# Four chained graph-attention layers on eight cores: activations kept feature-major between layers, scores in 32-row tiles over four PSUM banks

## The chip, the cores and the metric

The kernel runs on the 8 cores of one Trainium2 chip. Each core works on 8 of the 64 graphs and the cores don't talk to each other. The metric is the device time in microseconds of the slowest core. PE is the matrix engine, DVE is VectorE, ACT is ScalarE, POOL is GpSimd, SP issues the DMAs.

## The reference

The input is x (64 graphs, 128 nodes, 256 features) and adj (64, 128, 128). Four layers follow one another, all in float32:

```python
# layer 0, 8 heads of 32
q, k, v = (x @ W.T + b  for Wq, Wk, Wv)
attn = softmax(q @ k.T / sqrt(32) + log(clip(adj, 1e-8)))
x = layer_norm(x + (attn @ v) @ Wo.T + bo, gamma, beta)
# layer 1, one head, additive logits
f = x @ fc_w.T + fc_b
l = (f @ q_w + q_b) + (f @ k_w + k_b).T
l = leaky(l + (1 - adj) * -1e9)
x = softmax(l) @ f + x
# layer 2, 8 heads of 32
attn = softmax(Q @ K.T / sqrt(32) + a_i + c_j + b_g + log(adj + 1e-9))
x = attn @ V + x
# layer 3 is as layer 1, with weights of its own
```

## The kernel before

A core's 8 graphs are 4 pairs. An item is a pair in one of the two head-attention layers: items 0 to 3 are layer 0, items 4 to 7 are layer 2. A masked item m is a pair in layer 1 (0 to 3) or layer 3 (4 to 7). A hand-written order runs a loop over t: in step t the engines do the attention of item t, finish item t-1, prepare item t+1, and carry masked item m = t-2 (and the end of m-1). The last step, item 7, and the masked items 5, 6, 7 are written out as a tail. Every engine is a queue in program order; semaphores hold the data dependencies.

Activations live in `X` with a node per partition. Before each layer PE transposes them through PSUM: `pe_transpose_x` for items, `pe_masked_transpose_x` for masked items, four transposes a pair. ScalarE copies the result to a rounded high part (`act_high_x`, `act_masked_high_x`), VectorE subtracts it to get the low part (`dve_low_x`, `dve_masked_low_x`), and projections are the three products high x high, high x low, low x high: 12 matmuls for a pair. In layer 2 the attention output comes out feature-major and is copied and transposed back (`pe_transpose_out`). In layer 0 it gets a high and a low part (`act_out`, `dve_low_out`) and the output projection gives node-major rows, to which the layer norm is applied in three passes (`dve_residual`, `dve_center`, `dve_norm`).

Scores of one graph (`pe_scores`, L393) are four matmuls with a contraction of 64 rows: two heads of keys, masked with zeros (`KBD`, L910), against 64 rows of queries. An fp32 matmul shows as two records in the trace. Scores have two PSUM banks (`SC`), attention transposes two others (`AT`). One VectorE instruction adds the edge terms (L936), one takes the maximum of the heads (L945); ScalarE exponentiates eight heads in two halves (`act_exps`, L702), VectorE takes reciprocals, GpSimd scales (`pool_scale`, L1169), PE transposes the attention (`pe_transpose_att`, L409), ScalarE copies it out (`act_att`, L710), PE attends (`pe_attend`, L427).

Masked items end in `dve_masked_out` (L1059), which multiplies PSUM by the reciprocal of the softmax sum and adds the residual. The masked attend is L560, the masked transposes L542. The values of masked item m (`pe_masked_values`) stand on PE ahead of the queries of item t+1.

Of the kernel before, what the change touches and what calls it, by code (L numbers as in the profile page):

```python
# [24 lines left out]
P = 128  # L25
KT = D // P
HPT = P // DK
HPR = HPT // 2
# [24 lines left out]
C_QKW = C_BCOL + 7 * KT  # L53
# [3 lines left out]
R_GAMMA, R_BETA, R_ADD = 0, 1, 2  # L57
R_ROWS = R_ADD + 4
R_KQ = R_ROWS * D
# [10 lines left out]
def slot_of(h):  # L70

    return h % HPT // HPR * HPT + h // HPT * HPR + h % HPR

# [23 lines left out]
def build(nc, x, adj, weights, fc_rev, smalls, row_consts, out):  # L97
    ctx = ExitStack()
    with ctx:  # L99
# [3 lines left out]
        def sem(name):  # L103
# [9 lines left out]

        w_raw = sb("w_raw", [P, len(W_SLOTS), KT, D])
# [10 lines left out]
        rows = row_all[:, 0:R_KQ].rearrange("p (r d) -> p r d", d=D)  # L125
# [8 lines left out]
        KBD = sb("KBD", [P, KT, HPR, PN])  # L134
        head_mask = sb("head_mask", [P, HPR])
# [10 lines left out]
        oT = sb("oT", [P, KT, PN])  # L146
# [25 lines left out]
        SC = ctx.enter_context(nc.psum_tensor("SC", [P, H, N], FP32))  # L172
        AT = ctx.enter_context(nc.psum_tensor("AT", [P, H, N], FP32))
        bank_a, bank_d = (ctx.enter_context(nc.psum_tensor(f"bank_{n}", [P, 2 * D], FP32)) for n in "ad")
        bank_cb = ctx.enter_context(nc.psum_tensor("bank_cb", [P, 2, 2 * D], FP32))
        bank_c, bank_b = VB = [bank_cb[:, 0, :], bank_cb[:, 1, :]]
        at_banks, sc_banks = ([T[:, part, :].rearrange("p s n -> p (s n)") for part in (slice(0, HALF), slice(HALF, H))]
                              for T in (AT, SC))
        gate_bank = [bank_d, at_banks[0]]
        at_pair = AT[:, :, :].rearrange("p (j s) n -> p j (s n)", j=2)  # L180


        load_x0, load_x, load_adj = sem("load_x0"), sem("load_x"), sem("load_adj")
# [6 lines left out]
        const_set = sem("const_set")  # L190
        mask_zero, mask_set, warm_set = sem("mask_zero"), sem("mask_set"), sem("warm_set")
# [7 lines left out]
        xt_ready, xt_hi, xt_lo = sem("xt_ready"), sem("xt_hi"), sem("xt_lo")  # L199
# [7 lines left out]
        ot_hi, ot_lo, ot_copied = sem("ot_hi"), sem("ot_lo"), sem("ot_copied")  # L207
        out_ready, res_done, st_done, mv_done = sem("out_ready"), sem("res_done"), sem("st_done"), sem("mv_done")
        ve_done, rstd_done, z_done = sem("ve_done"), sem("rstd_done"), sem("z_done")
        x1_done, x3_done, xb_done = sem("x1_done"), sem("x3_done"), sem("xb_done")  # L210


        mxt_ready, mxt_hi, mxt_lo = sem("mxt_ready"), sem("mxt_hi"), sem("mxt_lo")
# [3 lines left out]
        mpt_ready, mpt_done, mpv_ready, mrec_done = (sem(n) for n in ("mpt_ready", "mpt_done", "mpv_ready", "mrec_done"))  # L217
        x24_done, mxb_done = sem("x24_done"), sem("mxb_done")
# [11 lines left out]
        def wait_out_read(eng, g):  # L230

            if g < 0:
                return
            if layer_of(g // 2) == 0:
                eng.wait_ge(ot_lo, g + 1)
            else:
                eng.wait_ge(ot_copied, g - G + 1)

        def query_bank(n):
            return bank_d if n == 0 else bank_b

        def key_bank(n):
            return at_banks[0] if n == 0 else bank_a

        def x_bank(m, j):

            if m == LAST - 1:
                return bank_b
            return at_banks[j] if m == LAST else bank_a

        def prob_bank(m, j):
            if m == LAST:
                return [at_banks[0], bank_a][j]
            return {LAST - 2: bank_c, LAST - 1: bank_b}.get(m, bank_a)

        def value_bank(m, j):  # L260
            return [bank_c, bank_a][j] if m == LAST - 1 else at_banks[j]

        def out_bank(item, j):

            return [sc_banks[1], bank_d][j] if item == LAST else bank_c

        def masked_out_bank(m, j):
            return at_banks[1] if m == LAST - 1 else out_bank(m, j)

        def attend_bank(n, j):  # L270
            return sc_banks[1] if n == LAST and j == 0 else bank_d

        def spread_bank(m, j):
            return {(LAST - 1, 1): bank_b, (LAST, 1): bank_a}.get((m, j), sc_banks[0])
# [36 lines left out]
        def transpose_pair(o, pair, js=BOTH):  # L311
            for k in range(KT):
                for j in js:
                    mm = nc.tensor.transpose(o[:, k * PN + j * N:k * PN + (j + 1) * N],  # L314
                                             X[:, 2 * pair + j, k * P:(k + 1) * P], ident)
            return mm

        def pe_warm(pe, products):


            pe.wait_ge(warm_set, 1)
            for _ in range(products):
                nc.tensor.matmul(AT[:, 0:HALF, :], warm[:, 0:P], warm[:, :], start=True, stop=True)

        def pe_transpose_x(pe, n):
            if n == 0:
                pe.wait_ge(load_small, 16)
                pe.wait_ge(load_x0, 16)
            elif layer_of(n) == 0:
                pe.wait_ge(load_x, 16)  # L330
            else:
                pe.wait_ge(x24_done, 2 * pair_of(n) + 2)
            wait(pe, k_done, n)
            wait(pe, mxt_lo, 2 * (n - MASKED_AFTER))
            transpose_pair(bank_a, pair_of(n)).then_inc(xt_ready, 1)

        def pe_queries(pe, n):
# [7 lines left out]
            if n:  # L345
                wait_edges_read(pe, n - 1)
            by_columns(pe, n, query_bank(n), WQ[layer_of(n)]).then_inc(q_ready, 1)

        def pe_keys(pe, n):
            if n == 0:  # L350
                pe.wait_ge(w_hi_done[WK[0]], 1)
                pe.wait_ge(xt_hi, 1)
            by_columns(pe, n, key_bank(n), WK[layer_of(n)]).then_inc(k_ready, 1)

        def pe_values(pe, n):
# [7 lines left out]
            if n >= 2:  # L363
                if layer_of(n - 2) == 0:
                    pe.wait_ge(res_done, n - 1)
                else:
                    pe.wait_ge(x3_done, 2 * (n - 1 - PAIRS))
            layer = layer_of(n)
            for j in range(2):
                cols = DX if layer else D  # L370
                mm = by_rows(VB[j][:, 0:cols], xT_hi, xT_lo, j, WV[layer], cols)
            mm.then_inc(v_ready, 1)

        def pe_spread_gate(pe, n):
# [919 lines left out]
```

## Time and profile before

| | |
|---|---|
| median of 3 runs | 167.54 us (167.34 to 168.49) |
| profiled execution, span of its slowest core | 173.4 us |
| spans of its eight cores | 169.4 to 173.4 us |
| first instruction of item 1's scores | 31.30 us |
| items 1 to 6 | 31.30 to 143.49 us |
| item 7 and the tail | 143.49 us to the end |
| busy: PE, VectorE, ScalarE, GpSimd | 152.7, 121.5, 111.4, 69.7 us |

The profiled execution is one execution with the profiler on. Its slowest core spans 173.4 us, 5.9 us over the median of the runs, so the median is 0.966 of the span. Shares of busy time are averages over stages. PE's records overlap one another, as matmuls are pipelined: what an instruction costs PE's queue is the distance from its start to the next start. A merged row of the timeline gives its start, its length and how many records it holds.

### The profile page before, as it was taken

What the parts mean: (1) busy time and instruction counts of PE and PEld (TensorE: products, weight loads), DVE (VectorE), ACT (ScalarE), POOL (GpSimd) and SP (SyncE); (2) the same over time, 40 slices, a digit from 0 to 9 for tenths busy, and PEclk for the clock granted to TensorE, in tenths of its full rate; (3) what the DMA queues carried; (4) which work ended last, traced back from release to release, by engine and by line L of the source; (5) the groups of instructions that cost most, each with busy time, mean ns of one, the idle gap of its engine ahead of it and who ended that gap; (6) DMA issues with size and microseconds to landing.
All of it is one profiled execution on the core that took longest, in us unless ns stands there. A gap on an engine that the chain in (4) does not pass through costs nothing. (4 is left out here: it accounts for less than half of the span.)

```text
span 173.4 us, 3428 instructions; the slowest of 8 cores (169.4 to 173.4 us)
## 1 busy us (share of the span) xinstructions
PE 152.7 (88%) x1132; PEld 125.9 (73%) x1132; DVE 121.5 (70%) x238; ACT 111.4 (64%) x400; POOL 69.7 (40%) x77
## 2 busy tenths in 40 slices
PE   6992599999976999979996999699999999977983
PEld 1781588779954799749974799469976996766761
DVE  0542454795779549987889868977756876968774
ACT  2427509996653875739583696619874987895760
POOL 1035013894378044524362144523452335367300
PEclk9997559885885588888888888888888888888887
DMA  5999710000000000000000000000000000100005
GB/s 134 224 326 260 235 53 0 0 2 6 0 0 0 4 0 0 0 0 6 0 2 0 4 2 0 0 4 2 0 4 0 0 0 4 60 4 4 0 0 181
DMA packets 4369, 6.59 MB, mean 38 GB/s; under 512 B 256, under 2 KB 3456, under 8 KB 4224
## 3 DMA queue, kind: packets, MB, share of 16 engines
q1 hardware_dynamic: 4208, 6.29, 12.3%
q8 instruction: 9, 0.15, 0.3%
q10 hardware_dynamic: 144, 0.08, 0.3%
q14 instruction: 8, 0.07, 0.1%
HBM read 5.32 MB, written 1.05 MB: 37 GB/s over the span
## 5 line engine op out<-in xcount | busy, mean ns | idle before, releaser
L1169 POOL TENSOR_TENSOR att<-att,rsum 128x512 f32<-128x512 f32 (+1 forms) x32 | 34.1, 1064 | 55.9 <-DVE rsum L953 55.9
L702 ACT ACTIVATE att<-att,negmax 128x128 f32<-128x128 f32 x128 | 49.8, 396 | 2.1 <-DVE negmax L945 2.1
L710 ACT COPY attT<-AT 128x1024 f32<-128x1024 f32 x16 | 16.2, 1011 | 15.4 <-PE AT L409 15.4
L702 ACT ACTIVATION_READ_ACCUMULATOR att<-att,negmax 128x1 f32 x128 | 24.8, 193 | 0.0
L393 PE MATMUL SC<-KBD,QT 64*128 64x256 f32 x128 | 22.8, 484 | 0.5 <-DVE att L936 0.4
L409 PE MATMUL AT<-small,att 128*128 128x128 f32 x128 | 19.8, 307 | 1.8 <-POOL att L1169 1.7
L945 DVE TENSOR_REDUCE negmax<-att 128x8 f32<-128x1024 f32 (+1 forms) x17 | 19.5, 1149 | 0.0
L409 PEld LDWEIGHTS AT<-small,att 128*128 128x128 f32 x128 | 16.8, 156 | 3.5 <-POOL att L1169 3.4
L393 PEld LDWEIGHTS SC<-KBD,QT 64*128 64x128 f32 x128 | 13.7, 227 | 5.1 <-issue 3.9
L314 PE MATMUL bank_a<-small,X 128*128 128x128 f32 x56 | 11.5, 343 | 6.6 <-DMA X<-in_x 3.2
L1191 POOL TENSOR_TENSOR X<-X,row_all 128x512 f32<-128x512 f32 (+1 forms) x9 | 10.3, 1150 | 16.4 <-PE bank_a L314 13.4
L314 PEld LDWEIGHTS bank_a<-small,X 128*128 128x128 f32 x56 | 8.1, 173 | 11.4 <-issue 3.0
L936 DVE TENSOR_TENSOR att<-SC,log_adj 128x1024 f32<-128x1024 f32 x8 | 9.7, 1216 | 6.1 <-ACT log_adj L765 4.5
L953 DVE RECIPROCAL rsum<-asum 128x4 f32<-128x4 f32 x32 | 5.5, 173 | 10.1 <-ACT att L702 9.9
L427 PE MATMUL bank_d<-attT,V 128*32 128x128 f32 x240 | 11.4, 317 | 0.1
L1184 POOL TENSOR_TENSOR X<-X,row_all 128x512 f32<-128x512 f32 x8 | 11.3, 1419 | 0.0
L910 DVE SCALAR_TENSOR_TENSOR KBD<-bank_a,small,head_mask 128x512 f32<-128x512 f32 x14 | 9.7, 736 | 1.7 <-PE bank_a L297 1.7
L681 ACT ACTIVATE QT<-bank_cb,bq 128x256 f32<-128x256 f32 x14 | 5.8, 471 | 7.7 <-PE bank_cb L297 7.7
L673 ACT CAST xT_hi<-bank_a 128x512 fp32r<-128x512 f32 x8 | 4.7, 585 | 9.0 <-PE bank_a L314 9.0
L560 PE MATMUL bank_cb<-VX,probT 128*128 128x256 f32 x24 | 7.5, 444 | 3.0 <-DVE edge_b L922 3.0
L279 PE MATMUL bank_cb<-w_hi,xT_hi 128*128 128x256 f32 (+1 forms) x32 | 10.1, 317 | 0.0
L936 DVE TENSOR_TENSOR att<-SC,edge_b 128x1024 f32<-128x1024 f32 x8 | 9.7, 1214 | 0.0
(182 smaller groups left out, 375.5 us busy)
## 6 DMA issues: line engine op xcount, KB each, us to landing
w_raw<-in_weights SPq DMA_DIRECT2D x1, 1280.0 KB, 15.7
w_raw<-in_weights SPq DMA_DIRECT2D x4, 256.0 KB, 5.8
row_all<-in_rows SPq DMA_DIRECT2D x1, 770.5 KB, 12.2
X<-in_x SPq DMA_DIRECT2D x1, 768.0 KB, 12.3
out<-X SPq DMA_DIRECT2D x3, 256.0 KB, 2.2
ADJ<-in_adj SPq DMA_DIRECT2D x1, 512.0 KB, 8.6
fc_raw<-in_fc_rev SPq DMA_DIRECT2D x1, 512.0 KB, 11.4
X<-in_x SPq DMA_DIRECT2D x1, 256.0 KB, 3.9
```

Source lines behind the costliest of these rows:

```text
L279: nc.tensor.matmul(o, l_hi, r_hi, start=start, stop=False)
L314: mm = nc.tensor.transpose(o[:, k * PN + j * N:k * PN + (j + 1) * N], X[:, 2 * pair + j, k * P:(k + 1) * P], ident)
L393: mm = nc.tensor.matmul(SC[:, at:at + HPR, :], QT[feats, m, part], KBD[feats, m, :, part], start=True, stop=True)
L409: mm = nc.tensor.transpose(AT[:, s, :], att[:, j, s, :], ident)
L427: mm = nc.tensor.matmul(attend_bank(n, j)[r * DK:(r + 1) * DK, j * D + m * N:j * D + (m + 1) * N], V[:, n % 2, j, h * DK:(h + 1) * DK], at ...
L702: ins = nc.scalar.activation(att[:, j, s, :], att[:, j, s, :], ACT.Exp, bias=negmax[:, j, s:s + 1], accum_out=asum[:, j, s:s + 1])
L710: nc.scalar.copy(attT[:, j, :, :], AT[:, :, :]).then_inc(at_done, 1)
L936: nc.vector.tensor_tensor(att[:, j, :, :], SC[:, :, :], edges.unsqueeze(1).broadcast_to([P, H, N]), ALU.add).then_inc(sum_done, 1)
L945: nc.vector.tensor_reduce(negmax[:, j, heads], att[:, j, heads, :], AX.X, ALU.max, negate=True)\
L1169: nc.gpsimd.tensor_tensor(att[:, j, part, :], att[:, j, part, :], rsum[:, j, part].unsqueeze(2).broadcast_to([P, part.stop - part.start, N ...
L1184: nc.gpsimd.tensor_tensor(xp, xp, row.unsqueeze(1).broadcast_to([P, 2, D]), ALU.add).then_inc(xb_done, 1)
L1191: nc.gpsimd.tensor_tensor(xp, xp, row.unsqueeze(1).broadcast_to([P, len(js), D]), ALU.add)\
```

## The change

Activations are kept feature-major, in five new SBUF tensors x0T to x4T. x comes in twice, transposed by the host (`x_t`, loaded first) and node-major (`X`, loaded last, for the residual of layer 0); the output leaves feature-major and the host transposes it. What follows from it:

- `pe_transpose_x`, `pe_masked_transpose_x` for layer 3, and `pe_transpose_out` go. For layer 1 `pe_transpose_x1` stays, with `dve_scale_x1`, which applies gamma and beta as per-partition columns on the way out of PSUM. `dve_center` and `dve_norm` become one pass.
- The high parts are made from SBUF. The low parts move from VectorE to GpSimd (`pool_low_x`, `pool_masked_low_x`), the former behind the first scale of the item.
- The masked attend yields features in rows, so the division by the softmax sum moves ahead of the masked transposes (`dve_masked_norm`), and the attend is four matmuls of 128 columns for two of 256. `dve_masked_out` and `dve_add_out` add bias columns and residuals; GpSimd's bias additions for layers 1 to 3 go.
- Scores are eight matmuls of 32 rows, row group r into PSUM bank r. Keys are no longer masked or doubled (`KF`). The attention transposes use two of these four banks, so the second scores of an item wait for the copy of the attention of the item before, and attention transposes wait for edge adds.
- The orders of all engines change with it. On PE the attend of the item before stands ahead of the second scores, and the masked values stand behind the queries and the output projection. On VectorE the second low output stands ahead of the second edge add. On ScalarE, when item t+1 is of layer 2, its high copy stands behind the first exponentials. The tail is written anew.

The core of the diff:

```diff
         def pe_scores(pe, n, j):
             wait(pe, sum_done, g)
+            wait(pe, at_done, g - 1)
...
-                for half in range(2):
-                    feats = slice(half * HPR * DK, (half + 1) * HPR * DK)
-                    at = half * HPT + m * HPR
-                    mm = nc.tensor.matmul(SC[:, at:at + HPR, :], QT[feats, m, part], KBD[feats, m, :, part],
+                for r in range(HPT):
+                    feats = slice(r * DK, (r + 1) * DK)
+                    mm = nc.tensor.matmul(bank[:, r, m * N:(m + 1) * N], QT[feats, m, part], KF[feats, m, part],
...
         def pe_transpose_att(pe, n, j):
+            pe.wait_ge(sum_done, min(g + 2, 2 * ITEMS))
...
         def pe_masked_transpose(pe, m, js):
-            pe.wait_ge(mexp_done, upto(m, js))
+            pe.wait_ge(mnorm_done, upto(m, js))
...
+        def dve_masked_norm(dve, m, js):
+            nc.vector.reciprocal(prec[:, b, part], psum1[:, b, part]).then_inc(mrec_done, len(js))
+            dve.wait_ge(mrec_done, upto(m, js))
+            for j in js:
+                nc.vector.tensor_scalar(prob[:, b, j, :], prob[:, b, j, :], prec[:, b, j:j + 1], None, ALU.mult)
...
+        def dve_scale_x1(dve, m):
+            for k in range(KT):
+                ins = nc.vector.tensor_scalar(x1T[:, m, k, :], bank_a[:, k * PN:(k + 1) * PN],
+                                              bcol[:, B_GAMMA, k:k + 1], bcol[:, B_BETA, k:k + 1], ALU.mult, ALU.add)
...
+        def pool_low_x(pool, n):
+            pool.wait_ge(xt_hi, n + 1)
+            src = (x2T if layer_of(n) else x0T)[:, pair_of(n), :, :]
+            nc.gpsimd.tensor_tensor(xT_lo[:, :, :], src, xT_hi[:, :, :].bitcast(FP32), ALU.subtract).then_inc(xt_lo, 1)
```

The orders of a loop step on PE and VectorE after the change, with gates and first-item exceptions left out:

```python
# PE
scores(t, 0); spread_gate(t); masked_transpose(m-1); transpose_att(t-1, 1); masked_attend(m-1)
transpose_x1(m)  # layer 1
attend(t-1, 1); scores(t, 1); queries(t+1)
project_out(t-1)  # layer 0
masked_values(m); keys(t+1); masked_spread(m); transpose_att(t, 0); values(t+1); attend(t, 0)
# VectorE (low_out, residual, norm if item t-1 is of layer 0, add_out if not)
edge_bias(t); add_edges(t, 0); low_out(t-1, 0); masked_norm(m-1); head_max(t, 0); scale_x1(m); masked_out(m-1)
low_out(t-1, 1); add_edges(t, 1); reciprocals(t, 0, 0); head_max(t, 1); reciprocals(t, 0, 1)
residual(t-1) or add_out(t-1); keys(t+1); reciprocals(t, 1, 0); masked_logits(m); reciprocals(t, 1, 1); norm(t-1)
# GpSimd
masked_low_x(m); scale(t, 0, 0); low_x(t+1); scale(t, 0, 1); inverse_std(t-1); scale(t, 1, 0); scale(t, 1, 1)
# ScalarE
values(t); masked_exps(m-1); out(t-1, 0); masked_probs(m-1); att(t-1, 1); masked_high_x(m)
high_x(t+1) if layer 0; exps(t, 0, 0); high_x(t+1) if layer 2; out(t-1, 1); exps(t, 0, 1)
masked_values(m); queries(t+1); exps(t, 1, 0); att(t, 0); exps(t, 1, 1)
```

## Rows read from the trace of the kernel before

**Rows 1.** The page, busy time of an engine, its share, instructions:
```profile
...
PE 152.7 (88%) x1132; PEld 125.9 (73%) x1132; DVE 121.5 (70%) x238; ACT 111.4 (64%) x400; POOL 69.7 (40%) x77
```

**Rows 2.** Windows, one per item (1 to 6, start of 7): length, busy, PEclk, DMA:
```profile
...
31.30:48.46 17.16, 17.00 (x146) 14.93 (x145) 12.44 (x26) 13.87 (x46) 11.02 (x11) 0.75 0.01 2
48.46:69.32 20.86, 18.43 (x138) 15.32 (x134) 15.81 (x27) 12.17 (x45) 10.54 (x10) 0.71 0.00 1
69.32:88.06 18.74, 17.33 (x145) 14.95 (x141) 15.95 (x30) 12.87 (x50) 7.88 (x8) 0.81 0.01 1
88.06:107.77 19.71, 17.93 (x147) 15.17 (x143) 16.57 (x32) 12.93 (x51) 7.90 (x8) 0.81 0.01 2
107.77:126.55 18.78, 16.84 (x138) 14.08 (x134) 15.08 (x26) 12.91 (x51) 6.98 (x6) 0.81 0.01 2
126.55:143.49 16.94, 16.61 (x139) 14.09 (x135) 11.85 (x22) 12.93 (x51) 6.67 (x6) 0.81 0.00 0
143.49:153.60 10.11, 9.16 (x72) 6.99 (x68) 8.15 (x17) 8.24 (x35) 5.25 (x5) 0.81 0.09 29
```

**Rows 3.** Timeline of PE, item 6: start us, merged length, instruction:
```profile
...
126.55 1.34 PE L393 MATMUL SC<-KBD,QT 64*128 64x256 f32 x8
127.83 0.49 PE L378 MATMUL bank_cb<-small,node_b 128*128 128x128 f32 x2
128.30 0.49 PE L542 MATMUL bank_a<-small,prob 128*128 128x128 f32 x2
...
129.67 1.23 PE L560 MATMUL bank_cb<-VX,probT 128*128 128x256 f32 x4
130.72 0.70 PE L314 MATMUL bank_a<-small,X 128*128 128x128 f32 x4
131.35 1.34 PE L393 MATMUL SC<-KBD,QT 64*128 64x256 f32 x8
...
136.07 0.70 PE L297 MATMUL bank_cb<-xT_hi,w_hi 128*128 128x256 f32 x4
...
137.66 0.70 PE L453 MATMUL bank_cb<-small,oT 128*128 128x128 f32 x4
...
142.82 0.74 PE L427 MATMUL bank_d<-attT,V 128*32 128x128 f32 x16
```

**Rows 4.** Groups by line and shape, whole span:
```profile
...
L702 ACT ACTIVATE att<-att,negmax 128x128 f32<-128x128 f32 x128 | 49.8, 396 | 2.1 <-DVE negmax L945 2.1
L1169 POOL TENSOR_TENSOR att<-att,rsum 128x512 f32<-128x512 f32 x31 | 33.2, 1071 | 55.4 <-DVE rsum L953 55.4
...
L945 DVE TENSOR_REDUCE negmax<-att 128x8 f32<-128x1024 f32 x15 | 18.2, 1212 | 0.0
...
L710 ACT COPY attT<-AT 128x1024 f32<-128x1024 f32 x16 | 16.2, 1011 | 15.4 <-PE AT L409 15.4
...
L314 PE MATMUL bank_a<-small,X 128*128 128x128 f32 x56 | 11.5, 343 | 6.6 <-DMA X<-in_x 3.2 <-DVE X L994 1.7 <-DVE mxT_lo L1009 1.6
...
L936 DVE TENSOR_TENSOR att<-SC,edge_b 128x1024 f32<-128x1024 f32 x8 | 9.7, 1214 | 0.0
...
L1175 POOL TENSOR_TENSOR w_lo<-w_raw,w_hi 128x512 fp32r<-128x512 f32 x5 | 6.2, 1256 | 0.2 <-ACT w_hi L668 0.2
```

**Rows 5.** Timelines of ScalarE and of VectorE, item 6:
```profile
...
126.89 0.58 ACT L691 COPY V<-bank_cb 128x512 f32<-128x512 f32 x1
...
134.40 0.69 DVE L901 TENSOR_TENSOR xT_lo<-bank_a,xT_hi 128x512 fp32r<-128x512 f32 x1 [0.40 <-ACT xT_hi L673]
```

**Rows 6.** Timeline of PE, items 2 and 5, idle before in brackets:
```profile
...
53.40 1.12 PE L314 MATMUL bank_a<-small,X 128*128 128x128 f32 x4 [1.73 <-DVE X L994]
54.62 2.08 PE L393 MATMUL SC<-KBD,QT 64*128 64x256 f32 x8
...
112.66 0.52 PE L560 MATMUL bank_cb<-VX,probT 128*128 128x256 f32 x1 [1.60 <-DVE edge_b L922]
```

**Rows 7.** The chain that ended last, its last output:
```profile
...
170.23 0.09 DVE X L1059
```

More of the change, by code:

```diff
@@ L94, in span, with build @@
     return slice(js[0] * width, (js[-1] + 1) * width)
-def build(nc, x, adj, weights, fc_rev, smalls, row_consts, out):
+def build(nc, x, x_t, adj, weights, fc_rev, smalls, row_consts, out):
     ctx = ExitStack()
@@ L168, in build @@
         prec = sb("prec", [P, 2, 2])
[L172 to L183, printed above, removed]
+        bank = ctx.enter_context(nc.psum_tensor("bank", [P, 2 * HPT, 2 * D], FP32))
+        A, B, C, E = range(HPT, 2 * HPT)
+        bank_a, bank_c, bank_e = bank[:, A, :], bank[:, C, :], bank[:, E, :]
+        scores = bank[:, 0:HPT, 0:KT * N]
+        at_banks = bank[:, HPT - 2:HPT, :]
+        load_xt0, load_xt, load_x, load_adj = sem("load_xt0"), sem("load_xt"), sem("load_x"), sem("load_adj")
         load_w = [sem(f"load_w_{s}") for s in W_SLOTS[:EARLY_W]]
@@ L309, in by_columns @@
             return mm
[L311 to L316, printed above, removed]
         def pe_warm(pe, products):
@@ L322, in pe_warm @@
             for _ in range(products):
[L323 to L335, printed above, removed]
+                nc.tensor.matmul(bank[:, 0, :], warm[:, 0:P], warm[:, :], start=True, stop=True)
         def pe_queries(pe, n):
@@ L735, in act_masked_values @@
             act.wait_ge(gate_const_done, f + 1)
[L736 to L742 removed]
+            first = value_bank(m, js[0])
+            part, src = slice(js[0], js[-1] + 1), bank[:, first:first + len(js), :]
+            nc.scalar.copy(VX[:, m % 3, part, 0:D + 1], src[:, :, 0:D + 1])
+            nc.scalar.activation(VX[:, m % 3, part, D + 1:DX], src[:, :, D + 1:DX], ACT.Identity,
+                                 bias=gate_const[:, f:f + 1]).then_inc(vx_done, len(js))
         def act_masked_exps(act, m, js):
@@ new lines, in dve_scale_x1 @@
+        def dve_scale_x1(dve, m):
+            dve.wait_ge(x1t_ready, m + 1)
+            for k in range(KT):
+                ins = nc.vector.tensor_scalar(x1T[:, m, k, :], bank_a[:, k * PN:(k + 1) * PN],
+                                              bcol[:, B_GAMMA, k:k + 1], bcol[:, B_BETA, k:k + 1], ALU.mult, ALU.add)
+            ins.then_inc(x1t_done, 1)
+        def dve_add_out(dve, n, js):
+            dve.wait_ge(pv_ready, upto(n, js))
+            cols = span(js, N)
+            for k in range(KT):
+                ins = nc.vector.scalar_tensor_tensor(x3T[:, pair_of(n), k, cols],
+                                                     attend_bank(n, js[0])[:, k * PN + cols.start:k * PN + cols.stop],
+                                                     bcol[:, B_V2, k:k + 1], x2T[:, pair_of(n), k, cols], ALU.add, ALU.add)
+            ins.then_inc(x3t_done, len(js))
@@ L1250, in _ @@
             sp.dma_start(w_raw[:, EARLY_W:], weights[:, EARLY_W:]).then_inc(load_rest, 16)
-            for first, last in ((0, 2), (2, 4), (4, 6), (6, 7), (7, 8)):
-                sp.wait_ge(x24_done, G + last)
-                sp.dma_start(out[first:last].rearrange("g p d -> p g d"), X[:, first:last, :]).then_inc(stored, 16)
-            sp.wait_ge(stored, 16 * 5)
+            sp.dma_start(X[:, :, :], x).then_inc(load_x, 16)
+            for p in range(PAIRS - 1):
+                sp.wait_ge(x24t_done, 2 * (PAIRS + p + 1))
+                sp.dma_start(out[:, p], x4T[:, p, :, :]).then_inc(stored, 16)
+            for j in range(2):
+                sp.wait_ge(x24t_done, 2 * LAST + j + 1)
+                part = slice(j * N, (j + 1) * N)
+                sp.dma_start(out[:, PAIRS - 1, :, part], x4T[:, PAIRS - 1, :, part]).then_inc(stored, 16)
+            sp.wait_ge(stored, 16 * (PAIRS + 1))
 def kernel(**inputs):
```

620 lines of the change are left out of this document (258 added, 362 removed).

## The prediction

> **What bounds the kernel now.** I read the busy shares first: PE is busy 152.7 of 173.4 us [rows 1]. An average hides stages, so I cut the span at the start of each item's first scores. Items 1 to 6 take 17.2, 20.9, 18.7, 19.7, 18.8 and 16.9 us, and PE is busy for all but 0.2 to 2.4 us of each [rows 2]. In item 6, the purest, PE's groups follow one another with almost no hole [rows 3]. So today every instruction taken from PE is worth its slot, as long as what PE waits for stays early. It does: the first scores start at 126.55, the masked transposes 1.75 us later, the second scores 4.8 us after the first, and the low half of the features for the queries is ready at 135.1, 8.5 us in, while the query matmuls start at 136.07, 9.5 us in [rows 3, 5]. Everything VectorE, ScalarE and GpSimd do has some 1 to 3 us of slack, not more. The change touches just these orders.
>
> **What comes off PE.** Slots are read start to start. A round of four feature transposes takes 0.63 us (130.72 to 131.35) [rows 3]. Of the 16 rounds (64 instructions, 56 in the first form and 8 in others [rows 4]) 12 go; the four rounds for x1 stay. The 16 transposes of attention outputs in the last four items also go, four more rounds. 16 x 0.63 = 10.1 us. Scores of one graph take 1.28 us now (126.55 to 127.83) [rows 3]. After, there are 16 records of 128 columns for 8 of 256, spread over four row groups. No row shows that form. The nearest is the attend group, 16 records of 128 columns over four column groups, 0.67 us (142.82 to 143.49) [rows 2, 3]; with no overlap it is 2.1 us, as the masked attend's records of 256 columns over the whole array take 1.05 us for four, 0.26 each, so 0.13 for 128 columns [rows 3]. I take 0.8, near the attend row, since both spread one stream over four groups; ends 0.67 and 2.1. That is 16 x 0.48 = 7.7 us less. PE work falls by about 18 us.
>
> What four groups give is also ruled on elsewhere. The Trainium skill (TensorEngine Tiling (Array Packing), Theoretical Speedup) promises up to 4 times for contractions of 32, against up to 2 times for 64; by it the scores fall to half of 1.28. The skill (TensorE: Matmul & The Clock Gate, LDWEIGHTS) also says that the load of 32 rows costs as much as that of 128, as columns set its time; by it the doubled count of 128-column loads speaks for the dear end. That is rival three below.
>
> **What the change makes PE wait for.** I walk item 6 with the new orders, in us from its first scores, durations from rows: exponentials of half a graph 4 x 0.39 = 1.55, attention copy 1.0, edge add 1.2, head maximum 1.2, GpSimd scale 1.05 [rows 4], high copy 0.6 by the copy of V, which has its size [rows 5]. GpSimd's low part is new for features; its nearest row is the same subtraction on weights, 1.2 [rows 4]; on VectorE it took 0.69 [rows 5].
>
> 1. ScalarE's copy of V ends at 1.4 (0.9 in the row, 0.5 later because ScalarE ends the item before later) [rows 5]. PE spreads the gate to 1.8, VectorE makes edge biases to 2.5, adds edges to 3.7.
> 2. New: probabilities are normalised by a reciprocal and two 128x128 multiplications before they are transposed, queued on VectorE behind the edge add. No row has that form; bounds 0.3 (two reciprocal-sized operations) and 1.2 (an edge add), I take 0.6: 4.3. The masked transposes leave PE at 4.4, not at 1.75, and all behind them waits: attention transposes to 5.75, masked attend (same passes, 1.05) to 6.85, attention copy to 7.0.
> 3. New: the second scores share banks with the attention transposes, so they need that copy, and PE has the attend ahead of them. They run 7.7 to 8.5, before 4.8 to 6.1. Edge add to 9.9, reciprocal 10.1.
> 4. ScalarE: masked high copy to 7.55, exponentials to 9.15, then the features' high copy to 9.75. Queries' first eight matmuls run 9.85 to 10.9.
> 5. New: GpSimd makes the low part behind its first scale, which waits for that reciprocal: scale 10.2 to 11.25, low part to 12.45. The last four query matmuls wait for it, 12.55 to 13.1. Before, queries ended at 11.1.
> 6. New: the masked values come behind the queries. From 13.1 PE has masked values 1.7, keys 1.6, spread 0.3, attention transposes 1.0, values 1.7, attend 0.7 = 7.0 us of matmuls (twelve to a projection, as the queries' twelve, 136.07 to 137.66, at 0.133) [rows 3]. The item ends at 20.1, before 16.9: +3.2.
>
> The VectorE savings (unmasked keys, one-pass norm, no PSUM low parts) and lighter scores lie beside these waits and pay nothing here; the cheaper second scores are in the walk.
>
> Items 1 to 4 are worse, as the item before them is of layer 0. VectorE now takes the low part of its second attention output before the second edge add, and that operand's high part leaves ScalarE only behind the exponentials of this item. Both parts have half the size of the feature parts, so I take 0.35 and 0.4 for them, from 0.58 and 0.69 [rows 5]. In item 3: masked norm done 3.3, second scores done 7.9, x1 transposed 6.45, scaled 7.4, its high copy 8.0, exponentials 9.55, high copy for item 4 at 10.1, attention output 10.45, its low part 10.9, edge add 12.05, reciprocal 12.2, scale 13.35, low part 14.5, queries end 15.15. Behind that stand output projection 1.6 and the same 7.0: 23.7, before 18.7, +5.0. Item 4 adds edge biases ahead (0.9 more) and gets 24.7, +5.0. Item 5, without the projection but with x1 scaling, 20.6, +1.8. Item 2 gets 21.3, +0.4 (the kernel before loses time there for its own reasons, to a late norm); item 1 gets 18.9, +1.7.
>
> Start: features come transposed by DMA, but the first scores wait for weights and item 0 for the gate matmuls and their DMA, so only one cheaper scores group, 0.7 us, is gained. The added 1 MB of row-major x is the last load and is wanted an item later; the constants shrink from 770 KB. I cost this at nothing, with 2 us on either side for another order of landing.
>
> Tail: from 143.49 to the last output at 170.3 are 26.8 us [rows 2, 7]. After, by the same walk: second scores end 8.3, masked values 5 end 10.4, masked values 6 need a low part that GpSimd makes behind a scale, 13.2 to 15.0; their copy stands on ScalarE behind both exponential halves and another exponential, 16.6; the spread behind that copy holds the attention transposes until 17.0 to 18.0. Attend 20.0, masked attend 5 21.1, second attention transposes 22.1, copy 23.3, exponentials 6 24.1, norm 24.7, last attend 25.8, last x3 26.7, high and low part 27.5, values 28.9, their copy 29.7, logits 31.2, exponentials and norm 32.05, transposes, copies, two attends and the last add 35.1. +8.3.
>
> **Sum.** 1.7 + 0.4 + 5.0 + 5.0 + 1.8 + 3.2 + 8.3 - 0.7 = +24.7 us. PE would idle two or three times in an item, 2 to 3 us each. After a hole of 1.73 us in item 2, following one of 0.59, the clock fell: transposes took 1.12 where the same row has 0.70, scores 2.08 where it has 1.34, for about 6 us in all; at a factor of 1.6 that is 2.4 us dearer [rows 3, 6]. After the 1.60 us hole of item 5 it stayed at 0.81 of full speed [rows 2, 6]. Item 2 pays already. I add two such falls on the path, 4.8 (ends 0 and 12). 173.4 + 29.5 = 202.9. The median of the runs, 167.54, is 0.966 of the profiled span; 167.54 + 0.966 x 29.5 = 196.0 us.
>
> **Rivals.**
> - PE stays the bound: the waits of steps 2 to 5 are shorter than I make them and the 17.8 us of PE work turn into time, with some 1.8 us of today's holes in items 4 and 5: 167.54 - 0.966 x 19.6 = 148.6. For it, PE is 88% busy today; against, the queue orders leave the second scores no earlier than the attention copy in any item. It decides if the low part is ready within some 9 us of an item's start. Chance 0.14; a partial form of it (most waits hidden, 155 to 165) 0.04.
> - The loop slows but the tail doesn't, as its five transposing groups go and its order is new: 167.54 + 0.966 x 16.4 = 183, without clock loss. 0.18.
> - The scores don't get cheaper, at 1.3 to 2.1 each: the second of each item is on the path, so 8 x 0.5 to 8 x 1.3, 200 to 206. 0.13. The 32-row tiling then does nothing it says.
> - Gains and waits cancel within 1%: 0.03.
>
> My forecast, waits in loop and tail and some cold clock, has 0.48, with 188 to 205 for itself. Faster is 0.14 + 0.04 = 0.18, the same 0.03, slower 0.79; about 1% is what a measurement of this kernel can tell from none. The range: 207 at the top, for dear scores or more falls of the clock; the bottom, 165, leaves out PE as the bound, 0.18 in all.
>
> **What would show it.** PE busy share under 75%, and in each of items 3 to 6 three holes: before the masked transposes (released by VectorE's probabilities), before the queries (ScalarE's high part) and inside them (GpSimd's low part). The low part would start 10 us or later into an item. Scores at 0.67 to 0.9 us a graph show step one; more than 1.28 refutes it. Item 3 longer than item 6 by 3 us or more shows the low-output order. If the low part starts earlier than 9 us, or PE shows no hole over 1 us, the walk is wrong and the time falls towards 150.

## The result and the profile after

The changed kernel takes 212.58 us (212.05 to 213.39, four runs) against 167.73 us (167.34 to 168.49) for the kernel before: 1.266 times, with an interval of 1.258 to 1.273. The forecast said slower, at 196.0, with 207 as its top. The time is 16.6 us above the one and 5.6 above the other. On all eight cores some executions of several of these kernels are a few per cent longer, with the cores of one die at a lower granted clock than the other's; the medians below are of all executions, and leaving out the longer ones moves none by more than 0.5 us, except where the table says so.

TensorE's busy time falls from 152.7 to 143.4 us while the span grows by 36.9 us (the profiled execution before was itself a long one, as is shown further down). The page of the changed kernel, busy times as in [rows 1], and below them the granted clock in tenths over 40 slices:

```profile
PE 143.4 (68%) x1226; PEld 127.3 (61%) x1226; DVE 107.8 (51%) x241; ACT 109.5 (52%) x393; POOL 71.5 (34%) x74
...
PEclk9998885589976988559979599696988587979996
```

The windows of the changed kernel answer to [rows 2]: start to item 1, items 1 to 6, and item 7 with the tail. Columns: length, busy time of PE, PEld, DVE, ACT and POOL, PEclk, DMA share, GB/s.

```profile
0.00:27.60 27.60, 19.46 (x135) 16.62 (x135) 11.84 (x23) 15.76 (x48) 10.25 (x16) 0.94 0.68 208
27.60:47.77 20.17, 17.50 (x156) 15.82 (x156) 11.27 (x24) 12.18 (x39) 11.44 (x11) 0.66 0.01 2
47.77:71.82 24.05, 15.59 (x151) 14.25 (x147) 12.02 (x24) 11.47 (x44) 11.18 (x11) 0.86 0.00 1
71.82:99.38 27.56, 18.90 (x161) 17.34 (x157) 13.82 (x31) 12.84 (x51) 8.87 (x9) 0.75 0.00 1
99.38:127.19 27.81, 18.13 (x162) 16.57 (x158) 14.34 (x33) 12.88 (x51) 8.86 (x9) 0.82 0.01 2
127.19:150.39 23.20, 16.09 (x151) 14.51 (x147) 12.81 (x28) 12.38 (x50) 6.71 (x6) 0.85 0.00 1
150.39:172.74 22.35, 16.65 (x146) 14.84 (x142) 10.93 (x25) 12.59 (x49) 6.61 (x6) 0.77 0.00 1
172.74:210.30 37.56, 21.05 (x192) 17.36 (x188) 20.79 (x58) 19.44 (x74) 7.55 (x7) 0.87 0.09 29
```

Before, TensorE had at most 2.4 us without work in an item. Now it has 2.7 us in item 1, 8.5 in item 2, 8.7 in item 3, 9.7 in item 4, 7.1 in item 5 and 5.7 in item 6. The six items grew from 112.2 to 145.1 us.

The timeline of TensorE in item 6 of the changed kernel shows where, beside [rows 3]. In brackets stand the idle time ahead of a row and what ended it:

```profile
151.83 0.43 PE L340 MATMUL bank<-small,node_b 128*128 128x128 f32 x2 [0.72 <-ACT V L620]
154.69 0.44 PE L488 MATMUL bank<-small,prob 128*128 128x128 f32 x2 [2.42 <-DVE prob L955]
...
155.87 1.92 PE L504 MATMUL bank<-probT,VX 128*128 128x128 f32 x8
157.71 1.08 PE L389 MATMUL bank<-attT,V 128*32 128x128 f32 x16
158.73 0.93 PE L356 MATMUL bank<-KF,QT 32*128 32x128 f32 x16
159.75 0.74 PE L277 MATMUL bank<-xT_hi,w_hi 128*128 128x256 f32 x4
...
163.44 1.22 PE L277 MATMUL bank<-xT_lo,w_hi 128*128 128x256 f32 x4 [2.47 <-POOL xT_lo L1070]
164.46 0.42 PE L259 MATMUL bank<-w_hi,mxT_hi 128*128 128x258 f32 x1
164.67 0.42 PE L260 MATMUL bank<-w_lo,mxT_hi 128*128 128x258 f32 x1
```

There are two long holes, one ahead of the masked transposes (L488) and one inside the queries (L277). The masked values behind the second hole step by 0.21 us from 164.46 on, where a step is 0.12 at the clock's high level (below). From 163.44 to about 170.8 TensorE has work without a pause and does it at the low level. A record of some 256 columns at 0.21 us is the 1.2 GHz level, at 0.12 the 2.4 GHz level. The two holes are 4.9 us long; what the low level costs this item is read from the control, below.

Item 3 has all three holes that the prediction named:

```profile
76.37 0.44 PE L488 MATMUL bank<-small,prob 128*128 128x128 f32 x2 [3.82 <-DVE prob L955]
...
84.49 1.19 PE L277 MATMUL bank<-xT_hi,w_hi 128*128 128x256 f32 x4 [2.66 <-issue]
...
88.61 1.22 PE L277 MATMUL bank<-xT_lo,w_hi 128*128 128x256 f32 x4 [2.07 <-POOL xT_lo L1070]
```

The profile names no releaser for the second of them; ScalarE's high part (L602) ended at 84.28, 0.2 us ahead of it.

GpSimd has the low part (L1070) behind the scale (L1057), as the prediction read from the order:

```profile
161.12 1.04 POOL L1057 TENSOR_TENSOR att<-att,rsum 128x512 f32<-128x512 f32 x1 [2.07 <-DVE rsum L865]
162.12 1.26 POOL L1070 TENSOR_TENSOR xT_lo<-x2T,xT_hi 128x512 fp32r<-128x512 f32 x1
```

### The profile page after: what moved, and what is told of

The parts are those of the page before. It is cut to its first block and busy times, and to the rows that moved or that the text cites. A ratio compares the mean times of both kernels' runs of the same rounds, so it can differ in the third digit from the quotient of the medians.

```text
span 210.3 us, 3543 instructions; the slowest of 8 cores (207.3 to 210.3 us)
## 1 busy us (share of the span) xinstructions
PE 143.4 (68%) x1226; PEld 127.3 (61%) x1226; DVE 107.8 (51%) x241; ACT 109.5 (52%) x393; POOL 71.5 (34%) x74
## 5 line engine op out<-in xcount | busy, mean ns | idle before, releaser
L1057 POOL TENSOR_TENSOR att<-att,rsum 128x512 f32<-128x512 f32 (+1 forms) x32 | 33.9, 1063 | 49.9 <-DVE rsum L865 49.9
L639 ACT COPY attT<-bank 128x1024 f32<-128x1024 f32 x16 | 16.2, 1014 | 15.7 <-PE bank L368 15.7
L277 PE MATMUL bank<-xT_lo,w_hi 128*128 128x256 f32 x64 | 14.7, 368 | 13.1 <-POOL xT_lo L1070 13.1
L368 PE MATMUL bank<-small,att 128*128 128x128 f32 x128 | 20.5, 313 | 4.3 <-issue 4.3
L277 PE MATMUL bank<-xT_hi,w_hi 128*128 128x256 f32 x64 | 13.7, 346 | 13.0 <-ACT xT_hi L602 5.5
L277 PEld LDWEIGHTS bank<-xT_lo,w_hi 128*128 128x128 f32 x64 | 12.4, 268 | 14.2 <-POOL xT_lo L1070 14.2
L368 PEld LDWEIGHTS bank<-small,att 128*128 128x128 f32 x128 | 17.7, 164 | 4.8 <-issue 4.7
L277 PEld LDWEIGHTS bank<-xT_hi,w_hi 128*128 128x128 f32 x64 | 11.3, 243 | 15.0 <-ACT xT_hi L602 6.4
L857 DVE TENSOR_REDUCE negmax<-att 128x8 f32<-128x1024 f32 (+1 forms) x17 | 19.5, 1152 | 0.0
L488 PE MATMUL bank<-small,prob 128*128 128x128 f32 x16 | 4.3, 345 | 18.8 <-DVE prob L955 18.8
L488 PEld LDWEIGHTS bank<-small,prob 128*128 128x128 f32 x16 | 1.9, 157 | 20.4 <-DVE prob L955 20.4
L259 PE MATMUL bank<-w_hi,mxT_hi 128*128 128x258 f32 x32 | 12.4, 387 | 2.1 <-issue 2.1
L356 PE MATMUL bank<-KF,QT 32*128 32x128 f32 x256 | 12.3, 309 | 1.2 <-ACT attT L639 1.2
L504 PE MATMUL bank<-probT,VX 128*128 128x128 f32 x64 | 12.3, 351 | 0.7 <-ACT probT L684 0.7
L277 PE MATMUL bank<-xT_hi,w_lo 128*128 128x256 f32 x64 | 12.7, 331 | 0.0
## 6 DMA issues: line engine op xcount, KB each, us to landing
fc_raw<-in_fc_rev SPq DMA_DIRECT2D x1, 512.0 KB, 11.7
```

The source lines that it names most:

```text
L259: nc.tensor.matmul(o, l_hi, r_hi, start=start, stop=False)
L277: return nc.tensor.matmul(o[:, m * PN:(m + 1) * PN], weight[:, w, k, m * P:(m + 1) * P], features[:, k, :], start=start, stop=stop)
L356: mm = nc.tensor.matmul(bank[:, r, m * N:(m + 1) * N], QT[feats, m, part], KF[feats, m, part], start=True, stop=True)
L368: mm = nc.tensor.transpose(at_banks[:, s // HALF, s % HALF * N:(s % HALF + 1) * N], att[:, j, s, :], ident)
L488: mm = nc.tensor.transpose(bank[:, prob_bank(m, j), j * N:(j + 1) * N], prob[:, m % 2, j, :], ident)
L504: mm = nc.tensor.matmul(bank[:, masked_out_bank(m, j), k * PN + j * N:k * PN + (j + 1) * N], VX[:, m % 3, j, k * P:(k + 1) * P], probT[:, ...
```

## The experiments

The first four edits ran on one chip, where the kernel before took 170.5 to 176.8 us, the control and the other three on another, where it took 168.8 to 175.7. The experiments are compared with the changed kernel, which took 212.58 us on the chip of the result and 212.27 on that of the control; it was not run on the chip of the first four. Item lengths are read between first scores, as in [rows 2]; "3 to 6" is the sum of those four items on the slowest core of the profiled execution.

| kernel | us (its runs) | items 1, 2 | 3, 4, 5, 6 | 3 to 6 | item 7 to the end |
|---|---|---|---|---|---|
| changed, first chip | 212.58 (212.05 to 213.39) | 20.2, 24.0 | 27.6, 27.8, 23.2, 22.4 | 100.9 | 37.6 |
| changed, again | 212.27 (211.97 to 213.0) | 20.5, 23.8 | 27.2, 29.1, 23.4, 18.7 | 98.4 | 41.4 |
| dummies in the holes | 202.89 (201.72 to 203.88) | 23.4, 22.8 | 23.6, 24.1, 20.7, 18.8 | 87.1 | 38.9 |
| low part first | 199.69 (198.12 to 200.79) | 19.0, 19.8 | 24.1, 25.7, 22.3, 18.4 | 90.4 | 42.3 |
| masked values first | 204.23 (204.07 to 212.43) | 19.2, 22.9 | 26.5, 25.1, 21.8, 18.1 | 91.5 | 41.0 |
| three orders | 194.92 (194.45 to 197.98) | 19.3, 21.9 | 20.8, 21.3, 21.8, 18.0 | 82.0 | 42.3 |
| three orders, dummies | 205.3 (204.39 to 207.32) | 22.2, 25.2 | 23.9, 24.7, 22.6, 19.9 | 91.1 | 36.1 |
| scores unshared | 208.69 (208.56 to 209.79) | 19.4, 23.0 | 27.2, 27.4, 23.1, 20.2 | 97.9 | 39.2 |
| old loop orders | 172.05, 172.12; the two longer ones 176.66, 176.76 | 16.9, 18.6 | 19.8, 19.5, 16.7, 15.1 | 71.2 | 42.5 |
| before (first profile, a span of 173.4) | 167.54 (167.34 to 168.49) | 17.2, 20.9 | 18.7, 19.7, 18.8, 16.9 | 74.2 | 29.9 |

**The control.** The changed kernel, unchanged.

> The changed kernel again, unedited, on the chip of this set of runs, as the base that the other edits are read against. By every theory its ratio to the kernel before is that measured first, 1.266, within 1.25 to 1.28.

It repeats the time, and item 6 on its slowest core is a find by itself. The code is the same, yet the item takes 18.65 us instead of 22.35. Its window and its timeline:

```profile
150.57:169.22 18.65, 12.59 (x147) 11.03 (x143) 10.65 (x23) 12.23 (x49) 6.62 (x6) 1.00 0.00 1
```

```profile
154.82 0.44 PE L488 MATMUL bank<-small,prob 128*128 128x128 f32 x2 [2.42 <-DVE prob L955]
...
155.97 1.06 PE L504 MATMUL bank<-probT,VX 128*128 128x128 f32 x8
157.33 0.65 PE L389 MATMUL bank<-attT,V 128*32 128x128 f32 x16 [0.30 <-ACT attT L639]
...
159.81 0.75 PE L277 MATMUL bank<-xT_hi,w_hi 128*128 128x256 f32 x4 [1.18 <-ACT xT_hi L602]
...
162.40 0.74 PE L277 MATMUL bank<-xT_lo,w_hi 128*128 128x256 f32 x4 [1.38 <-POOL xT_lo L1070]
162.99 0.28 PE L259 MATMUL bank<-w_hi,mxT_hi 128*128 128x258 f32 x1
163.10 0.28 PE L260 MATMUL bank<-w_lo,mxT_hi 128*128 128x258 f32 x1
```

The first hole is 2.42 us in both. Here the clock stayed at 1.00 behind it. The masked attend steps 1.06 us where the other core has 1.84 (155.87 to 157.71). The second scores come 7.3 us into the item instead of 8.3, the last query group 11.8 instead of 13.1, and from the masked values to the next scores it is 6.23 us (162.99 to 169.22) for 8.28 (164.46 to 172.74). So one item costs 3.7 us more when the clock falls in it, and the same first hole lets it fall on one core and not on another. The other cores of the two profiled executions say the same: of 16, twelve took 22.3 or 22.4 us for item 6 at a granted clock of 0.77, three took 19.9 at 0.91, and this one 18.7 at 1.00. The Trainium skill (TensorE: Matmul & The Clock Gate, Part 1) says that the number of slow matmuls at the start of one kernel differs from run to run. Here it differs inside the loop too, from core to core, as these clocks show.

The hole of 1.18 us ahead of the queries is the third one of the prediction. Where the second scores came a microsecond later, it was gone.

**Dummies in the holes.** In items 3 to 6, 22 bf16 products of zeros go into the holes, results unread: eight ahead of the masked transposes, six ahead of the queries, eight ahead of their last four. Items 1 and 2 have no masked transposes and get fourteen. They keep TensorE at work and change no order.

```diff
+        def pe_fill(pe, b, products):
+            for _ in range(products):
+                nc.tensor.matmul(bank[:, b, :], warm[:, 0:P], warm[:, :], start=True, stop=True)
...
                 if exists(m - 1):
+                    pe_fill(pe, A, 8)
                     pe_masked_transpose(pe, m - 1, BOTH)
```

> The changed kernel with dummy bf16 products of zeros put into PE's three holes of each item (8 ahead of the masked transposes, 6 ahead of the queries, 8 ahead of the queries' last four), so that PE doesn't idle; no dependency is changed. Theory: the 16 us by which items 1 to 6 exceed my walk are cold matmuls after each hole, so keeping PE busy gives back 10 to 16 us: 197 to 203 us. Rival: the waits themselves are longer than walked and the clock is only a by-product: 209 to 214 us, or more where the dummies outlast a hole.

202.89 us: 9.4 us less time for more instructions, as the theory of the clock said. The windows of items 1 to 6:

```profile
28.39:51.78 23.39, 20.47 (x169) 16.32 (x170) 11.24 (x24) 12.18 (x39) 11.43 (x11) 0.71 0.00 1
51.78:74.59 22.81, 19.34 (x163) 15.75 (x161) 12.03 (x24) 11.48 (x44) 11.16 (x11) 0.78 0.00 1
74.59:98.15 23.56, 18.58 (x181) 14.54 (x179) 13.82 (x31) 12.83 (x51) 8.87 (x9) 1.00 0.01 2
98.15:122.23 24.08, 19.05 (x183) 14.78 (x181) 14.35 (x33) 12.89 (x52) 8.88 (x9) 1.00 0.00 1
122.23:142.93 20.70, 17.32 (x170) 13.42 (x168) 12.79 (x28) 12.37 (x50) 6.71 (x6) 1.00 0.01 2
142.93:161.71 18.78, 16.75 (x167) 13.05 (x165) 10.68 (x24) 12.26 (x50) 6.62 (x6) 1.00 0.00 1
```

In items 3 to 6 the clock is 1.00 throughout and they sum to 87.1 us, against 98.4 and 100.9 without dummies. The walk of the prediction gives them 23.7 + 24.7 + 20.6 + 20.1 = 89.1. With the clock held up, the walk is right within 2 us, though its matmuls were priced from rows at 0.81. The waits alone make the items as long as forecast; the low clock adds 11 to 14 us to these four.

On this core items 1 and 2 stayed at 0.71 and 0.78, and item 1 is 3 us longer than without dummies. Single other cores of the same execution had it higher there: core 1 took 18.1 us for item 1 at 0.91, core 4 took 21.3 for item 2 at 1.00. The walk has 18.9 and 21.3, and the changed kernel took 20.2 at 0.66 and 24.0 at 0.86. So in items 1 and 2 too the excess over the walk, 4 us, is of the size of what the clock takes. Why the dummies left it low on most cores there isn't shown.

**Single orders.** The low part of the queries' features ahead of GpSimd's scale:

```diff
-                pool_scale(pool, t, 0, 0)
                 if t:
                     pool_low_x(pool, t + 1)
+                pool_scale(pool, t, 0, 0)
```

> The changed kernel with one order undone: GpSimd makes the features' low part ahead of the item's first scale instead of behind it. Theory of the chain (second edge add, reciprocal, scale, low part, last query matmuls): 3 us in items 2, 3 and 4, 1 to 2 us in items 5 and 6, 8 to 12 us in all: 201 to 205 us. Rival, that only PE's clock matters and the holes are slack: 211 to 214 us.

199.69 us, 12.6 less and better than its range. In item 6 of it (first scores at 138.26) the low part starts 10.2 us in instead of 11.7, and the hole inside the queries goes from 2.47 to 0.16 us:

```profile
148.47 1.29 POOL L1070 TENSOR_TENSOR xT_lo<-x2T,xT_hi 128x512 fp32r<-128x512 f32 x1 [0.72 <-ACT xT_hi L602]
```

```profile
149.81 0.74 PE L277 MATMUL bank<-xT_lo,w_hi 128*128 128x256 f32 x4 [0.16 <-POOL xT_lo L1070]
150.39 0.28 PE L259 MATMUL bank<-w_hi,mxT_hi 128*128 128x258 f32 x1
150.51 0.28 PE L260 MATMUL bank<-w_lo,mxT_hi 128*128 128x258 f32 x1
```

Behind it the masked values step by 0.12 us, not 0.21. One hole less takes its own length away, and the slow stretch behind it is gone too.

The masked values ahead of the queries, so that work which is ready covers the wait:

```diff
+                if exists(m):
+                    pe_masked_values(pe, m, BOTH)
                 pe_queries(pe, t + 1)
                 if exists(t - 1) and layer_of(t - 1) == 0:
                     pe_project_out(pe, t - 1)
-                if exists(m):
-                    pe_masked_values(pe, m, BOTH)
```

> The changed kernel with one order undone: the masked values stand on PE ahead of the queries, as before the change, and so fill the hole in front of the queries' low part. Theory: 1.7 us (2.4 where cold) of work moves into the hole in each of five items, and ScalarE gets its values earlier: 8 to 12 us less, 201 to 205 us. Rival, that the masked values' own wait for the second edge add just moves the hole ahead: within 2 us of 212.6.

204.23 us, 8.0 less and within its range.

**Three orders together.** Both edits, and VectorE's second low output behind the second edge add and the first reciprocal.

```diff
+                dve_add_edges(dve, t, 1)
+                dve_reciprocals(dve, t, 0, 0)
                 if exists(t - 1) and layer_of(t - 1) == 0:
                     dve_low_out(dve, t - 1, 1)
-                dve_add_edges(dve, t, 1)
-                dve_reciprocals(dve, t, 0, 0)
```

> The changed kernel with three orders undone together: low part ahead of the scale, second low output behind the second edge add, masked values ahead of the queries. Theory, that the three orders are most of the loss in the loop: 20 to 27 us less, 186 to 193 us. If the holes overlap so that one order hides another, 194 to 200. Rival, that the shared banks and the norm ahead of the masked transposes are the loss: over 203 us.

194.92 us, 17.4 less, in the range given for holes that overlap. The two orders alone sum to 20.6: both cover the same hole. Items 3 and 4, those with the low output of layer 0, gain most (27.2 and 29.1 to 20.8 and 21.3). The low output's order was not run alone.

**Three orders with dummies.**

> The three orders undone as in the run before, which gave 1.12 of the kernel before, and PE's holes filled with dummy products of zeros as in the first run. Theory of two separate causes, holes and a cold clock in what follows them: another 6 to 10 us, 1.06 to 1.09. Rival, that with the orders undone the holes are too short to let the clock fall: 1.11 to 1.14, as the dummies then only delay.

205.3 us, 10.4 slower than without the dummies, which neither theory expected, though the clock was higher (0.92 to 1.00 in items 3 to 6). Each item grew by 0.8 to 3.4 us. The timelines show where. In item 3 the dummies stand on the path:

```profile
87.12 2.77 PE L302 MATMUL bank<-warm 128*128 128x512 bf16 x6
89.33 1.38 PE L277 MATMUL bank<-xT_hi,w_hi 128*128 128x256 f32 x4
...
91.03 1.90 PE L302 MATMUL bank<-warm 128*128 128x512 bf16 x8
92.58 0.82 PE L277 MATMUL bank<-xT_lo,w_hi 128*128 128x256 f32 x4
```

They take 2.21 and 1.55 us of TensorE's queue. Without them the three query groups of that item follow one another at 81.77, 82.24 and 82.71 us: the new orders had left no hole there, and the item grew by 3.0. What the remaining falls of the clock cost with the three orders, this run can't tell.

**Scores unshared.** The scores go back to 64-row matmuls with masked keys in two banks of their own, and the attention transposes to two others. All orders stay as changed. The waits that the sharing made are gone, all but that of the last transposes for the last edge add.

```diff
-            wait(pe, at_done, g - 1)
...
-                for r in range(HPT):
-                    feats = slice(r * DK, (r + 1) * DK)
-                    mm = nc.tensor.matmul(bank[:, r, m * N:(m + 1) * N], QT[feats, m, part], KF[feats, m, part],
+                for half in range(2):
+                    feats = slice(half * HPR * DK, (half + 1) * HPR * DK)
+                    o = bank[:, half, m * HPR * N:(m + 1) * HPR * N].rearrange("p (s n) -> p s n", s=HPR)
+                    mm = nc.tensor.matmul(o, QT[feats, m, part], KBD[feats, m, :, part], start=True, stop=True)
```

> The changed kernel with the scores alone undone: 64-row form with masked, doubled keys over two banks, attention transposes with two banks of their own, so the second scores wait for no attention copy and the attention transposes for no edge add. All orders stay as changed. Theory: PE's queue has the attend, and with it that same copy, ahead of the second scores anyway, so unsharing frees nothing and the scores get dearer by 0.6 us each, half of them on the path: 0 to 7 us slower than the changed kernel, 1.26 to 1.31 of the kernel before. Rival, that the shared banks are what costs: 1.20 or less.

208.69 us, 3.6 less, where no gain was expected. Neither theory fits. The scores got dearer (1.14 merged for 0.73) and the time still fell. The second scores came as late as before (9.3, 9.6, 9.4, 8.4 us into items 3 to 6; 9.3, 9.9, 9.5, 8.3 in the changed kernel). So the shared banks don't hold them: they stand behind the masked transposes, the masked attend and the attend. Items 3 to 5 are as long as on most cores of the changed kernel (27.2, 27.4, 23.1). What fell is item 2 (23.0, where the changed kernel has 23.8 to 24.9) and item 6, which took 20.2 or 20.3 us at 0.92 on all eight cores. So much of the gain lies where the clock stood higher; why it did isn't shown.

**Old loop orders.** The three orders, scores unshared, and three places put back as before: attention transposes ahead of the masked transposes, second scores ahead of the attend, and VectorE's norm of the probabilities ahead of the first edge add. Feature-major activations, GpSimd's low parts, the norm ahead of the transposes and the new tail stay.

```diff
-                if exists(m - 1):
-                    pe_masked_transpose(pe, m - 1, BOTH)
                 if t == 1:
                     pe_attend(pe, 0, 0)
                 if exists(t - 1):
                     pe_transpose_att(pe, t - 1, 1)
+                if exists(m - 1):
+                    pe_masked_transpose(pe, m - 1, BOTH)
...
+                if exists(t):
+                    pe_scores(pe, t, 1)
                 if exists(t - 1):
                     pe_attend(pe, t - 1, 1)
-                if exists(t):
-                    pe_scores(pe, t, 1)
...
+                if exists(m - 1):
+                    dve_masked_norm(dve, m - 1, BOTH)
                 dve_add_edges(dve, t, 0)
```

> Feature-major activations with the scores and banks of the kernel before and near its orders: the three orders undone, the second scores ahead of the attend, the attention transposes ahead of the masked ones, the norm of the probabilities ahead of the first edge add; the tail stays as changed. Theory: items 1 to 6 come down to 16.5 to 19 us each, near the kernel before, and what remains is the changed tail, 8 us longer: 1.02 to 1.07. If feature-major activations cost by themselves (low parts on GpSimd, norm ahead of the transposes) in any order: 1.10 or more. If they pay once the orders are right: under 1.00.

172.05 and 172.12 us, where the kernel before took 169.13 on that chip: about 1.02, in its range. Of the 45 us some 40 are gone, with the activations still feature-major. Its profiled execution took longer (176.8, and 174.9 on the slowest core), so its absolute times are high. Item 6, and item 7 with the tail:

```profile
117.32:132.41 15.09, 13.28 (x131) 11.22 (x127) 11.12 (x24) 12.51 (x48) 6.66 (x6) 1.00 0.00 1
132.41:174.90 42.49, 27.32 (x176) 21.93 (x172) 21.39 (x59) 19.43 (x74) 7.56 (x7) 0.72 0.07 26
```

Item 7 starts at 132.41 us, before at 143.49 [rows 2], and the rest takes 42.5 for 29.9. Of the 11.1 us gained up to there, 5.5 lie ahead of item 1, which starts at 25.78 instead of 31.30. The loops can't be compared by these lengths, as the clock is 0.90 to 1.00 here and 0.71 to 0.81 in [rows 2]. At 1.00 in both, item 1 takes 15.4 us here (core 6) and 14.5 in the kernel before (its core 4). So it isn't shown that the loop is shorter than before. The tail is longer, and in part by the clock: on core 6 it took 36.1 us at 0.91. In item 6 the second scores run 5.0 us in, and no hole is over 1 us:

```profile
119.35 1.09 PE L371 MATMUL bank<-small,att 128*128 128x128 f32 x8 [0.37 <-POOL att L1062]
...
121.22 1.16 PE L507 MATMUL bank<-probT,VX 128*128 128x128 f32 x8 [0.51 <-ACT probT L687]
122.31 1.13 PE L359 MATMUL bank<-KBD,QT 64*128 64x256 f32 x8
123.37 0.64 PE L392 MATMUL bank<-attT,V 128*32 128x128 f32 x16
124.86 0.36 PE L262 MATMUL bank<-w_hi,mxT_hi 128*128 128x258 f32 x1 [0.84 <-DVE att L852]
```

In its tail the waits are the masked chain's, and the clock is at 0.72 with them:

```profile
136.49 0.44 PE L491 MATMUL bank<-small,prob 128*128 128x128 f32 x2 [2.42 <-DVE prob L960]
...
149.39 0.69 PE L476 MATMUL bank<-small,VX 128*128 128x128 f32 x2 [1.05 <-ACT VX L670]
149.87 1.91 PE L371 MATMUL bank<-small,att 128*128 128x128 f32 x8
...
160.38 0.44 PE L491 MATMUL bank<-small,prob 128*128 128x128 f32 x2 [2.65 <-DVE prob L960]
```

The attention transposes of the last item start at 149.87, behind a spread that waits for ScalarE's copy of the values. No tail in another order was run, and no version here is shown to beat the kernel before.

## Why the prediction was wrong, step by step

- **The bound and the direction: right.** TensorE lost work and gained waits. Of the signs named ahead, PE's share is 68% (under 75 was said) and item 3 is 5.2 us longer than item 6 (3 or more). The three holes stand in item 3 (3.82, 2.66 and 2.07 us) and in the control's item 6 (2.42, 1.18, 1.38). Item 6 of the first profile has two of them, as ScalarE's high part was ready when its second scores ended.
- **Scores: right.** 0.8 was taken; at full clock a graph's 16 records merge to 0.73 us and step by about 0.72, and the 64-row form steps 1.06 (122.31 to 123.37 above). At the same clock a graph's scores are 0.34 us cheaper, not 0.48, and fall to 0.68 of the 64-row form, not to the half that the prediction quotes. The rival of dear scores fell.
- **Steps 1 to 5 in item 6: right.** Measured (forecast): spread 1.44 (1.5), masked transposes 4.30 (4.4), second scores 8.34 (7.7), queries 9.36 (9.85), GpSimd's scale 10.7 (10.2), low part 11.7 (11.25), last query group 13.05 (12.55). The closeness of the later ones is in part luck: on the control's core, at a clock of 1.00, the second scores stand at 7.33, the scale at 9.5, the last query group at 11.8, and the item ends at 18.65 where the walk has 20.1.
- **Step 3, its cause: half.** It put the late second scores on the shared banks and on the attend ahead of them. Unsharing left them as late. With the three old places together they came 5.0 us into item 6; which of the three did it isn't shown.
- **Items 3 and 4: a wait left out, and made up for.** The walk left out that VectorE's layer norm of the item before (L901, 1.45 us) stands in its queue ahead of the first edge add. In item 3 it begins 1.0 us in, and the masked transposes come at 4.55, where 3.4 was walked. At a clock of 1.00, with the dummies, the two items still took 23.6 and 24.1 us for 23.7 and 24.7 walked, so other steps of the walk were too long by as much.

The timeline of VectorE there:

```profile
72.81 1.45 DVE L901 TENSOR_SCALAR X<-yres,mv,rstd 128x256 f32<-128x256 f32 x2
74.18 1.21 DVE L846 TENSOR_TENSOR att<-bank,log_adj 128x1024 f32<-128x1024 f32 x1
```

- **The rivals: none held.** TensorE as the bound would have needed the low part within 9 us, and it came after 11.7. The tail did slow down, against the rival that let it off.
- **Tail: right as a sum, but the clock moves it.** 35.1 us to the last output is 38.2 to the end of the span (3.1 lie between); measured are 37.6 at a clock of 0.87 and, in the control, 41.4 at 0.76. The start gave 3.0 us more than walked (27.6 for 30.6).
- **The clock: the step that failed.** "I add two such falls on the path, 4.8." In the first profile every item had one at least. Items 3 to 6 are 11 to 14 us longer than with the clock held at 1.00, and the loop is 15.8 us above the walk in all. Of these 15.8 us, 11.8 lie in items 3 to 6 and 4.0 in items 1 and 2. The upper end given for the term, 12, was near for items 3 to 6; the value taken was not, though its own rows had items at 0.71 and 0.75 [rows 2].
- **The scale from profile to median: the second step that failed.** The sum was 202.9 us of span, and 0.966 made 196.0 of it, since the profiled execution before was 5.9 us longer than the median. The changed kernel's median is 2.3 us longer than its span, so 6.9 + 2.3 = 9.2 us of the miss lie here. In each execution on record with the spans of its cores, the time is 1.7 to 1.9 us above the slowest span (212.18 for 210.3 here). By that the profiled execution before, with 173.4 of span, is one of about 175.2 us, an estimate, for a median of 167.5. Its cores have granted clocks of 0.80 to 0.84, those of the execution of 169.13 us on the control's chip 0.93 to 0.95. The factor carried the length of a long execution over to the changed kernel, whose waits have lengths of their own (norms, copies, scales) and were as long as in the rows before: one exponential 397 ns on the mean for 396, one scale 1063 for 1071 [rows 4]. The other 7.4 us are 15.8 of loop, less 3.0 of start, 0.6 of tail and the 4.8 that were allowed: 16.6 together.

Open are why the clock stayed low in items 1 and 2 with dummies, the low output's order alone, the late norm alone, and the 32-row scores in the old orders: the old places were only run together with the unshared scores and the three orders.

## What to carry to other kernels

Work taken off the busiest engine pays only if what it waits for moves up with it: put the new waits behind work that is ready, and give the operand that another engine waits for the first place in its queue. When a walk finds a hole of 1 to 3 us on TensorE in each pass of a loop, price it with the low clock behind it, in every pass, and keep both ends in the range. When a change turns a busy engine into a chain of waits, the walked length is the forecast of the new span: take it as it is, and add only what lies outside a span. First see whether the profiled execution is a typical one: put its slowest span, and here 1.7 to 1.9 us, beside the median.

## What the runs showed of the hardware

- Fp32 scores of 32 rows over four row groups and four banks step 0.72 us a graph at a clock of 1.00 (in the run with dummies, 130.11 to 130.99 less a pause of 0.16), against 1.06 for the 64-row form with half the records (122.31 to 123.37, above). That is 1.5 times, and over 16 graphs 5.4 us of TensorE's time.
- The kernel before stands at 0.81 in items 3 to 6 on all eight cores, with at most 1.9 us of TensorE's time free in an item [rows 2]. Four items with dummies, and the control's item 6, stand at 1.00. Four query matmuls step 0.53 us in the kernel before (136.07 to 136.60) and 0.47 in the control's item 6 (164.44 to 164.91), so they are 1.13 times as long at 0.81 as at 1.00. Its item 1 took 14.5 us at 1.00 (core 4), 16.1 at 0.81 (core 1) and 17.2 at 0.75 (core 2). The Trainium skill (TensorE: Matmul & The Clock Gate, Seeing it yourself) states a limit at 13/16 of the clock, 0.81, once three cores of a die run dense matmuls; the granted clock in the rows agrees with the number. No run here varied the number of busy cores.
- Bf16 products of zeros in its holes took item 3 from 0.75 to 1.00 of the clock and from 27.2 or 27.6 to 23.6 us. With the three orders the same products made every item longer, by 0.8 to 3.4 us.
- One item of one program took 22.3, 19.9 or 18.7 us at granted clocks of 0.77, 0.91 and 1.00, core by core, with the same instructions.
